# Four blocks of value products in two of four steps instead of one in each, second attention layer

### Which function is being tuned?

```python
q = hidden_state @ Wq + bq
k = hidden_state @ Wk + bk
v = hidden_state @ Wv + bv
q = q.reshape(b, s, NH, HD).transpose(0, 2, 1, 3)
scores = jnp.einsum('bhqd,bkd->bhqk', q, k) * scale
probs = jax.nn.softmax(scores, axis=-1)
out = jnp.einsum('bhqk,bkd->bhqd', probs, v)
out = out.transpose(0, 2, 1, 3).reshape(b, s, NH * HD)
return out @ Wo + bo
```

### Which lines change?

A table `KEYS_AT` says which quarters of the keys a step of a group takes. In the first attention it is one per step, as before. In the second it is none in step 0, quarters 0 and 1 in step 1, quarters 2 and 3 in step 2, and none in step 3. The waits ahead of the first block (all exponentials of the group, the values, the emptied bank) move with it from step 0 to step 1, and the signal that the group is summed comes in step 2 instead of step 3. ScalarE's, VectorE's and GpSimd's programs and the DMA transfers stay as they are.

```diff
+    KEYS_AT = ((0,), (1,), (2,), (3,)) if causal else ((), (0, 1), (2, 3), ())
...
-                            if j == 0:
+                            if 0 in KEYS_AT[j]:
...
-                            kb = j
-                            q0 = kb * P if causal else 0
-                            c0 = start_of[kb]
-                            for hh in range(GH):
-                                head = gp * GH + hh if causal else 0
-                                mm = pe.matmul(o_ps[32 * hh:32 * hh + 32, 0, q0:S], vo[:, pp, kb, head, :],
-                                               probs[:, gp % 2, hh, c0:c0 + S - q0], start=kb == 0, stop=kb == TB - 1)
-                            if j == GH - 1:
-                                mm.then_inc(pv_done, 1)
+                            for kb in KEYS_AT[j]:
+                                q0 = kb * P if causal else 0
+                                c0 = start_of[kb]
+                                for hh in range(GH):
+                                    head = gp * GH + hh if causal else 0
+                                    mm = pe.matmul(o_ps[32 * hh:32 * hh + 32, 0, q0:S], vo[:, pp, kb, head, :],
+                                                   probs[:, gp % 2, hh, c0:c0 + S - q0], start=kb == 0, stop=kb == TB - 1)
+                                if kb == TB - 1:
+                                    mm.then_inc(pv_done, 1)
```

### What does the profiler show before the change?

How to read it: one execution, slowest core, us unless ns; L and a number is a source line. 1 busy time by engine, 2 the same in 40 slices (tenths; PEclk the granted TensorE clock), 3 DMA queues, 4 the chain that set the end, 5 groups by cost and what they waited for, 6 DMA issues and landing times. The chain is left out here.

```text
span 3394.2 us, 60198 instructions
## 1 busy us (share of the span) xinstructions
PE 2891.7 (85%) x19160; PEld 2156.5 (64%) x19160; DVE 2155.1 (63%) x5261; ACT 1816.8 (54%) x3453; POOL 1626.5 (48%) x1752
## 2 busy tenths in 40 slices
PE   4999999999996666399999939999999999996575
PEld 3677777767764555399999924555555555546565
DVE  4667676676764444544444428888888888864566
ACT  2555555555563333166666626666666666652244
POOL 5455464554633777678888841122122122014466
PEclk8999999999997788699999969999999999995588
DMA  4556656565543566678888852323323322204432
GB/s 97 121 97 129 115 100 134 96 129 111 104 83 119 188 206 204 207 136 143 145 145 145 141 127 72 87 64 82 88 64 82 88 63 63 51 23 162 135 107 84
DMA packets 271532, 385.04 MB, mean 113 GB/s; under 512 B 36478, under 2 KB 218239, under 8 KB 262016
## 3 DMA queue, kind: packets, MB, share of 16 engines
q1 hardware_dynamic: 213248, 292.27, 36.8%
q0 software_dynamic: 57984, 88.91, 13.0%
HBM read 197.54 MB, written 180.88 MB: 111 GB/s over the span
## 5 line engine op out<-in xcount | busy, mean ns | idle before, releaser
L535 ACT ACTIVATE l_probs<-l_ps_exp 128x512 f32<-128x512 f32 (+1 forms) x1792 | 944.0, 570 | 641.2 <-PE l_ps_exp L389 638.0
L366 PE MATMUL l_ps_max<-l_k_stack,l_q_stack 126*128 126x512 f32 (+3 forms) x2048 | 754.8, 388 | 45.3 <-DMA l_k_stack<-l_k_stacked 22.7
L740 DVE TENSOR_REDUCE l_row_max<-l_ps_max 128x1 f32<-128x512 f32 x1024 | 661.5, 682 | 131.9 <-PE l_ps_max L366 125.6
L389 PE MATMUL l_ps_exp<-l_q_stack,l_k_stack 128*128 128x512 f32 (+3 forms) x2048 | 696.5, 382 | 11.1 <-ACT l_probs L535 10.5
L366 PEld LDWEIGHTS l_ps_max<-l_k_stack,l_q_stack 126*128 126x128 f32 x2048 | 394.6, 193 | 187.8 <-DVE l_row_max L740 88.3
L413 PE MATMUL l_ps_o<-l_probs,l_v_ones 128*32 128x512 f32 (+3 forms) x4096 | 465.7, 527 | 24.0 <-POOL l_probs L790 11.7
L2154 POOL DMA_INDIRECT x_sum<-e_y_tile,e_x_tile x272 | 422.7, 1554 | 118.9 <-issue 76.6
L389 PEld LDWEIGHTS l_ps_exp<-l_q_stack,l_k_stack 128*128 128x128 f32 x2048 | 370.6, 191 | 131.8 <-ACT l_probs L535 62.7
L790 POOL TENSOR_SCALAR_AFFINE_SELECT l_probs<-l_probs 128x384 f32<-128x384 f32 (+1 forms) x512 | 198.0, 411 | 333.0 <-ACT l_probs L535 333.0
L1905 POOL DMA_INDIRECT e_sorted_rows<-e_x_rows,e_positions x256 | 279.1, 1090 | 99.8 <-issue 76.2
L754 DVE TENSOR_REDUCE l_row_max<-l_ps_max 128x1 f32<-128x384 f32 (+1 forms) x512 | 302.2, 613 | 2.5 <-PE l_ps_max L369 2.3
(11 more groups left out here) (322 smaller groups left out, 6669.1 us busy)
## 6 DMA issues: line engine op xcount, KB each, us to landing
l_q_stack<-l_q_stacked SPq DMA_DIRECT2D x384, 128.0 KB, 4.8
e_x_tile<-e_sorted_rows SPq DMA_DIRECT2D x272, 138.0 KB
l_q_stacked<-l_q_parts SPq DMA_DIRECT2D x32, 1024.0 KB, 4.5
l_k_stack<-l_k_stacked SPq DMA_DIRECT2D x192, 128.0 KB, 7.2
l_x_terms<-x_sum SPq DMA_DIRECT2D x48, 512.0 KB, 6.0
l_k_stacked<-l_k_parts SPq DMA_DIRECT2D x16, 1024.0 KB, 4.8
e_x_tile<-e_sorted_rows SPq DMA_DIRECT2D x72, 132.0 KB, 2.2
l_x_to_turn<-x SPq DMA_DIRECT2D x16, 512.0 KB, 4.6
```

The source lines that it names most:

```text
L366: mm = pe.matmul(m_ps[:, m_bank(("max", n)), col:col + w], qs[0:MAX_ROW, hm, qb * P:(qb + 1) * P], kr, start=True, stop=not causal)
L389: mm = pe.matmul(e_ps[:, e_bank(s, bk), col:col + w], kr, qs[:, s, q0:S], start=True, stop=True)
L535: act.activation(probs[:, g % 2, j, c * S:c * S + width[c]], e_ps[:, e_bank(s, c), 0:width[c]], ACT.Exp, scale=SCALE).then_inc(e_exped, 1)
L740: dve.tensor_reduce(col, m_ps[:, m_bank(("max", n)), :], AX.X, ALU.max).then_inc(m_reduced, 1)
```

### How fast was the old version?

| | |
|---|---|
| median of three runs | 3397.43 us (3391.53 to 3397.48) |
| profiled execution, its own time | 3396.11 us |
| its span in the trace | 3394.2 us |
| busy over the span: TensorE, VectorE, ScalarE, GpSimd | 85%, 63%, 54%, 48% |
| mean granted clock of TensorE | 0.921 |
| value products (L413), both layers | 465.7 us busy |

### Faster or slower?

Slower: a run takes 0.55% more time than it did.

The kernel became slower: median 3412.86 us (3409.2 to 3417.76, five runs) against 3395.07 us before (3391.53 to 3397.48, five runs), a ratio of 1.0055 with a 95% interval of 1.004 to 1.0069. That is 18 us more, where 16 us less, 3380 us, had been forecast, and it lies above the forecast's range of 3352 to 3404 us.

What follows compares the result with a forecast made beforehand. TensorE was taken to bound the second attention layer; 1.6 + 1.4 - 2 = 1.0 us gained a batch, over 16 batches 16 us, with the first layer unchanged, gave 3380 us, range 3352 to 3404.

Steps and rivals of the forecast that it cites:

- TensorE as the bound: Second attention layer: TensorE sets the pace, busy 231.38 of 240 us at full clock, against VectorE 204.67 and ScalarE 160.73.
- Joining two value blocks saves 0.2 us each, 1.6 us a batch: TensorE, steps 1 and 2: back-to-back value blocks save changeovers, estimated 0.2 us per joined block, eight a batch, 1.6 us.
- The waits of the transposes in steps 1 and 2 vanish, 1.4 us a batch: TensorE's 0.53 and 0.88 us waits for the transposes' bank, emptied by VectorE, vanish behind one more value block: 1.4 us.
- The two adjacent steps without a value block cost 2 us a batch, at the row-max banks: Steps 3 and 0: VectorE's row-score reductions, with three banks, cause 0.3 to 1.3 us new waiting a group, some 2 a batch.
- other work: VectorE's work besides nine row-score reductions (6.1 us) between packed steps; with it about 7.8 us, an estimate, against TensorE's 6.5 to 8.5.
- The way to the other side: VectorE starves in packed steps, delaying TensorE 1.5 us in each of 64 groups: 96 us lost, about 3445 us; slower 0.18.

### Why was the prediction wrong?

**The main cause of the 18 us.** Taking the value block out of the last step of each group of four uncovered a wait for one PSUM bank. Through it the second attention passes its projections of queries, keys and values, its output products and most of its transposes. At the ends of steps 3, 7 and 11 of a batch's sixteen, which are last steps of groups, TensorE needs that bank for the next product; VectorE frees it with the normalisation of four heads' outputs, which stands in its queue behind row maxima of 0.68 us each. With its value block of about 1 us in that step, TensorE came late enough. Without it, it waits some 1.1 us at each of the three places, and 0.9 us more at the end of step 12, the first step of the fourth group, where the block that is missing there had covered the wait for the residual sum. By the distances between the starts of products, the first products into the bank at these places and at three others cost 5.81 us a batch instead of 2.09. Where the blocks are missing decides: with only the last steps freed of their block the kernel took 3413.54 us, no faster than the change itself, with only the first steps freed 3386.91 us, against 3394.66 us before. With the normalisation moved ahead of the last step's row maxima and all else as in the change it took 3394.91 us, 18 us less than the change. Of these, 6 us are won by that move in the kernel before too (3388.76 us), so that about 12 us hang on what the change uncovered there. The change costs the other 6 us with the normalisation first in both kernels too; a full batch then lasts 63.14 us in either, so they lie outside the full batches, and their cause stays open.

**TensorE as the bound: held as a mean, not at the places that count.** It stayed the engine with the least idle time, at full granted clock, 223.85 of 240 us busy after against 231.38 before; at the ends of the steps named above VectorE set the pace.

**Joining two value blocks saves 0.2 us each, 1.6 us a batch: held.** The second block of a pair adds 0.86 us (1.85 less 0.99), where a block by itself holds the engine 0.99 us and costs 0.10 more on the way in. Over the batch the blocks and the changes to and from them, with their waits, became 3.3 us cheaper. Of that, 1.9 us are waits that ended; 0.4 us of new waiting of row-score products, which now follow each other where a block had been, is already taken off. So 3.3 - 1.9 + 0.4, or 1.8 us, is left for the eight joinings, some 0.2 us each.

**The waits of the transposes in steps 1 and 2 vanish, 1.4 us a batch: held.** These waits for VectorE's low part of the transposed input, 11.4 and 11.5 us between 2000 and 2900 us of the trace before, are down to 3.1 us for the first and no longer among the listed waits for the second. By the start distances they had cost 1.5 us a batch. A wait for the emptied bank of the value products, 0.4 us a batch, which the prediction had not named, went too; together that made the 1.9 us.

**The two adjacent steps without a value block cost 2 us a batch, at the row-max banks: this is the step that failed.** The prediction looked for the loss where two steps without a value block drain VectorE's row maxima, and counted only the nine of twelve reductions that three banks ask for, beside VectorE's "other work" as a lump. That lump holds the normalisation, which has a consumer of its own on TensorE, through the bank of the transposes, at the very end of such a step. The prediction counted that bank only for the 1.4 us to be gained and put nothing for new waits there. They came first and cost 3.7 us a batch, some 2.8 for the normalisation at steps 3, 7 and 11 and 0.9 for the residual sum at step 12. New waiting for row-max banks came to 0.4 us a batch, 0.6 if the small delays of row-score products behind exponent scores are counted in. The 2 us were also low by the prediction's own numbers: 0.3 to 1.3 us in each of four groups is 1.2 to 5.2 us a batch, and with the middle, 3.2, the forecast gain of 1.0 us would have been a loss of 0.2. With 3.7 in place of 2 the sum of 1.6 + 1.4 - 2 = 1.0 us gained a batch becomes 0.7 us lost; measured is 0.84 (63.53 to 64.37 us). Over the twelve full batches, not sixteen as the prediction took it, that is 10 us. The rest lies at the ends of the layer, most of it in the last two batches (58.6 against 56.8 us from the fifteenth batch's first exponential to the sixteenth's, then 76.7 against 72.9 to the last output), and was not traced to single waits.

**The way to the other side was right in direction, and named a second limit that does exist.** It was put as VectorE starving through the steps with two blocks and holding TensorE back in those without by 1.5 us in every group, giving 3445 us. VectorE does hold it back, but through the bank of the transposes, at three steps of a batch and once more in step 12; that VectorE starves does not show in the total of its waits for row scores, which fell from 113.5 to 100.0 us between 2000 and 2900 us. When the bank's wait was taken away by normalising first, 0.65 us of row-max waiting appeared in every group in its place, so that of 2.9 us given back by the bank only 1.24 us a batch remained. In a last step without its block TensorE needs 1.9 us for its eight products (0.23 us each), VectorE 2.5 us for four maxima and 0.7 for the normalisation: by this estimate VectorE falls 1.3 us behind in the step, and the order of its queue has a say in which product waits. A second bank for the transposes was not tried: the row scores hold three banks, the exponent scores three, the output and the transposes one each.

### What carries over to other kernels?

Work that looks movable on the busiest engine may be covering someone else's latency: before it is taken out of a step, list every bank or buffer that the engine takes again at the end of that step, who frees it, and what stands ahead of the freeing operation in that engine's queue. Compare the engines' loads step by step and not by their mean: VectorE was busy for 204.67 of 240 us in this layer, 85%, which leaves room on average and none in a step in which TensorE has only 1.9 us to do and VectorE 3.2. Of two halves of a change, one can pay and the other cost more; here taking the value block out of the first step of each group alone gained 8 us on the kernel before (3386.91 against 3394.66 us), and out of the last step alone lost 19 (3413.54 us). And a repair has to be tried on the kernel before as well: normalising first took 18 us off the change, but 6 us off the kernel before, so that with it the change still costs about 6 us (3394.91 against 3388.76 us).

### What did the runs show of the hardware that was not expected?

The idle time that the trace lists before a product is less than what the wait costs: at the end of step 3 after the change 0.82 us are listed, where some 1.1 us are lost by the distance of the starts (1.31 less the 0.24 of before), since the row of the product ahead runs on after the engine could have taken the next one. With the normalisation moved first, a row-score product starts 0.87 us after the product ahead of it, 0.64 more than 0.23, and 0.47 us are listed; a distance of 0.33 us just behind it has nothing listed beside it. The Trainium skill says in "Perfetto Trace Analysis", section "Tensor Engine Instruction (MATMUL, LD_WEIGHTS)", that TensorE's end times are estimated and not observed; rows here agree: row-score products last 0.40 us by their rows, while the next product starts 0.23 us after them.
